# Attention with its keys ordered by token half, and three smaller changes to a fused two-layer kernel

## What was changed

The 256 keys of a batch are ordered by token half, and by source within each half, where they were ordered by source. The second key half is multiplied only with the second half of the queries: three score products per group where there were four, exponentials of 768 columns where there were 1,024, and a second pass of `values` of 256 columns where there were 512. The key projection has weights of 64 columns without the zero columns, in two products of 256 tokens each into the two halves of the partitions. Each key store reads 64 partitions with rows twice as long. The value copies are made in four pieces by halves of the partitions. In `body` some units stand elsewhere, and the last split of the keys is done in one piece. VectorE's first weight copy waits for all 11 expert loads where it waited for 5. The last result loads and the output stores are issued half by SP and half by ScalarE.

```diff
@@ -98,7 +98,7 @@
 
 
         qd = nc.dram_tensor("q_parts_by_row", [B, 3, HD, 2 * H0 * HQ], BF16, kind="Internal").ap()
-        kd = nc.dram_tensor("k_parts_by_row", [B, 6 * HD, G0 * 2, P], BF16, kind="Internal").ap()
+        kd = nc.dram_tensor("k_parts_by_row", [B, 6 * HD, G0, 2 * P], BF16, kind="Internal").ap()
         hd = nc.dram_tensor("rows", [T, D], F32, kind="Internal").ap()
 
         yd = nc.dram_tensor("results", [2 * T + NT * P, D], F32, kind="Internal").ap()
...
@@ -300,8 +301,8 @@
                 self.eng.wait_ge(self.s, self.dyn + self.n)
 
 
-        Q_SPLIT = [3, 3, 3, 3, 6, 6, 9, 9]
-        K_SPLIT = [1, 1, 1, 1, 6, 6, 9, 9]
+        Q_SPLIT = [3, 3, 3, 3, 6, 6, 8, 8]
+        K_SPLIT = [1, 1, 1, 1, 4, 4, 4, 4]
 
         def q_store(eng, b):
 
@@ -315,8 +316,10 @@
 
             eng.wait_ge(S["qk_split"], K_SPLIT[b])
             for j, r0, n in ((0, 0, 3), (1, 3, 2), (2, 5, 1)):
-                eng.dma_start(kd[b, HD * r0:HD * (r0 + n)].rearrange("(n d) g t -> (d g) n t", n=n),
-                              k_parts[:, j, P * b:P * (b + 1)].unsqueeze(1).to_broadcast([P, n, P])
+                at_b = HALF * (b // 4) + 2 * P * (b % 2)
+                eng.dma_start(kd[b, HD * r0:HD * (r0 + n)].rearrange("(n d) g x -> (d g) n x", n=n),
+                              k_parts[64 * (b // 2 % 2):64 * (b // 2 % 2) + 64, j, at_b:at_b + 2 * P]
+                              .unsqueeze(1).to_broadcast([64, n, 2 * P])
                               ).then_inc(k_out[b % 2], 16)
 
         def stack_load(sp, b, p):
...
@@ -345,16 +348,21 @@
         def toep_sem(h):
             return (0, EARLY_T) if h < EARLY_T else (1 + (h - EARLY_T) // 2, 2)
 
-        def results_in(sp, L):
+        def results_in(q, L, choices=(0, 1)):
 
             m, n = M[L], MOE[L]["tiles"]
-            sp.wait_ge(m["stored"][0], 16 * ((n + 1) // 2))
-            sp.wait_ge(m["stored"][1], 16 * (n // 2))
+            q.wait_ge(m["stored"][0], 16 * ((n + 1) // 2))
+            q.wait_ge(m["stored"][1], 16 * (n // 2))
             for b in range(0, B, 2):
-                for k in range(2):
-                    sp.dma_start(y_in[k][:, b:b + 2, :],
-                                 yd[T * k + P * b:T * k + P * (b + 2), :].rearrange("(b p) d -> p b d", p=P)
-                                 ).then_inc(m["gathered"][b // 2], 16)
+                for k in choices:
+                    q.dma_start(y_in[k][:, b:b + 2, :],
+                                yd[T * k + P * b:T * k + P * (b + 2), :].rearrange("(b p) d -> p b d", p=P)
+                                ).then_inc(m["gathered"][b // 2], 16)
+
+        def rows_back(q, b):
+
+            q.wait_ge(M[1]["combined"], 2 * (b - b % 2) + 3 + b % 2)
+            q.dma_start(out[b], x_sb[:, b, :]).then_inc(S["out_done"], 16)
 
         @block.sync
         def _(sp):
...
@@ -462,10 +470,9 @@
             sp.dma_start(sgu, a["sgu"]).then_inc(S["lay1_in"], 16)
             sp.dma_start(sdn, a["sdn"]).then_inc(S["lay1_in"], 16)
             rows_out(sp, 3)
-            results_in(sp, 1)
-            for b in range(B):
-                sp.wait_ge(M[1]["combined"], 2 * (b - b % 2) + 3 + b % 2)
-                sp.dma_start(out[b], x_sb[:, b, :]).then_inc(S["out_done"], 16)
+            results_in(sp, 1, (0,))
+            for b in range(0, B, 2):
+                rows_back(sp, b)
             sp.wait_ge(S["out_done"], 16 * B)
 
 
@@ -538,7 +545,7 @@
 
             def v_copy(b):
 
-                pool.wait_ge(S["v_copied"], 1 if b < 4 else 2)
+                pool.wait_ge(S["v_copied"], 4 if b < 4 else 8)
                 if b >= BUFS:
                     pool.wait_ge(S["pv_done"], 2 * (b - BUFS) + 2)
                 pool.tensor_copy(v_buf[:, b % BUFS, :, :, 0:HD], v_all[:, b]).then_inc(S["v_ready"], 1)
@@ -738,7 +745,7 @@
                                     ).then_inc(m["w1_staged"], 1)
 
                 dve.wait_ge(m["experts_found"], 1)
-                dve.wait_ge(expert_in, 16 * 5)
+                dve.wait_ge(expert_in, 16 * 11)
                 dve.wait_ge(S["h_out"], 16 * 4)
                 stage_w1(0, 0, True)
                 stage_w1(1, 1, True)
@@ -937,8 +944,8 @@
                 if b + 1 < B:
                     split_max(b + 1, (b + 1) % BUFS)
                 ahead(2, 0)
-                if b < 2:
-                    split(5, 2 * b, 2)
+                if b == 0:
+                    split(5, 0, 4)
                 if b > 0:
                     add_attention(b - 1)
                     count_in(b - 1)
@@ -1130,8 +1137,12 @@
             def v_out(i):
 
                 act.wait_ge(S["v_proj"], i + 1)
-                act.activation(v_all[:, 4 * i:4 * i + 4, :, :, :].rearrange("p b s g d -> p (b s g d)"), bk(2),
-                               ACT.Copy).then_inc(S["v_copied"], 1)
+                for s in range(2):
+                    for h in range(2):
+                        act.activation(v_all[64 * s:64 * s + 64, 4 * i:4 * i + 4, h, :, :]
+                                       .rearrange("p b g d -> p b (g d)"),
+                                       bk(2)[64 * h:64 * h + 64].rearrange("p (b s n) -> p b s n", b=4, s=2)[:, :, s, :],
+                                       ACT.Copy).then_inc(S["v_copied"], 1)
 
             copy_rows(act, 0, range(4))
             for u in UORDER[0:3]:
@@ -1145,7 +1156,7 @@
                 act.wait_ge(S["st_done"], 8 * b + g + 1)
                 if not (isinstance(b, int) and b == 0):
                     act.wait_ge(S["pv_done"], 2 * b - 1 + g // 4)
-                act.activation(p_buf[g], st_ps[g % 2][:, :, :].rearrange("p s n -> p (s n)"), ACT.Exp
+                act.activation(p_buf[g][:, 0:768], st_ps[g % 2][:, :, :].rearrange("p s n -> p (s n)")[:, 0:768], ACT.Exp
                                ).then_inc(S["exp_done"], 1)
 
             def copy_half(b, hh, first=False):
@@ -1180,8 +1191,8 @@
                     copy_oT(b - 1)
                 exps(b, 5)
                 exps(b, 6)
+                exps(b, 7)
                 copy_half(b, 0, b == 0)
-                exps(b, 7)
 
             v_out(0)
             for b in range(B):
@@ -1208,6 +1219,9 @@
                 store_y(h)
             copy_rows(act, 3)
             moe_scalar(act, 1)
+            results_in(act, 1, (1,))
+            for b in range(1, B, 2):
+                rows_back(act, b)
 
 
         def turn_rows(pe, n, batches=range(B), after=None):
@@ -1425,9 +1439,17 @@
             def project(u, c):
 
                 hf, m = divmod(u, 3)
-                w = wq[:, :, P * m:P * (m + 1)] if m < 2 else wk
-                ins = pe.matmul(bk(u), w[:, c, :], src(c)[:, HALF * hf:HALF * (hf + 1)],
-                                start=(c == 0), stop=(c == 3))
+                if m < 2:
+                    ins = pe.matmul(bk(u), wq[:, c, P * m:P * (m + 1)], src(c)[:, HALF * hf:HALF * (hf + 1)],
+                                    start=(c == 0), stop=(c == 3))
+                else:
+                    for i in range(2):
+                        at_i = HALF * hf + 2 * P * i
+                        ins = pe.matmul(bk(u)[64 * i:64 * i + 64, :]
+                                        .rearrange("p (x s t) -> p x s t", s=2, t=HQ)[:, :, 1 - c // 2, :],
+                                        wk[:, c, :],
+                                        src(c)[:, at_i:at_i + 2 * P].rearrange("p (x t) -> p x t", t=HQ),
+                                        start=(c % 2 == 0), stop=(c % 2 == 1))
                 if c == 3:
                     ins.then_inc(S["qk_proj"], 1)
 
...
@@ -1505,28 +1527,33 @@
                     pe.wait_ge(m_in[p], 48 * (b // BUFS + 1))
                 if b > 0 or g > 1:
                     pe.wait_ge(S["exp_done"], 8 * b + g - 1)
-                for s, f in ((0, 0), (0, 1), (1, 0), (1, 1)):
-                    ins = pe.matmul(st_ps[g % 2][:, s, 256 * f:256 * (f + 1)], k_stack[p][0:NQ, f, g, s, :],
+                for h, f in ((0, 0), (0, 1), (1, 1)):
+                    at_s = 256 * f if h == 0 else 0
+                    ins = pe.matmul(st_ps[g % 2][:, h, at_s:at_s + 256], k_stack[p][0:NQ, f, g, P * h:P * (h + 1)],
                                 q_stack[p][0:NQ, 512 * g:512 * (g + 1)].rearrange("p (h f c) -> p h f c", h=2, f=2)[:, :, f, :],
                                 start=True, stop=True)
                 ins.then_inc(S["st_done"], 1)
 
-            def values(b, hh, s):
+            def values(b, hh, h):
 
                 p = b % BUFS
-                if s == 0:
+                if h == 0:
                     pe.wait_ge(S["exp_done"], 8 * b + 4 * hh + 4)
                     if hh == 0:
                         pe.wait_ge(S["v_ready"], b + 1)
                         if b == 0:
-                            pe.wait_ge(S["v_copied"], 2)
+                            pe.wait_ge(S["v_copied"], 8)
                     if b > 0 or hh > 0:
                         pe.wait_ge(S["norm_done"], 2 * b + hh)
```

(51 more changed lines are left out.)

## The computation

```python
def _attend(q, k, v):                      # H = 32 heads of 8, 8 key heads, T = 128
    rel = pos[None, :] - pos[:, None]
    alibi = slopes[:, None, None] * rel
    bias = jnp.concatenate([alibi, alibi], axis=-1)
    delta = -rel
    ssm_mask = (delta >= 0) & (delta < 64)
    att_mask = (delta >= 0) & (delta < 32)
    mask = jnp.concatenate([ssm_mask, att_mask], axis=-1)
    scores = einsum('bhqd,bhkd->bhqk', q, k) / sqrt(8) + bias[None]
    scores = jnp.where(mask[None, None], scores, -inf)
    return einsum('bhqk,bhkd->bhqd', softmax(scores), v)
q = heads(concat([ssm_states, hidden_states]) @ Wq)
kcat = concat([heads(ssm_states @ Wsk), heads(hidden_states @ Wk)])    # 256 keys
vcat = concat([heads(ssm_states @ Wsv), heads(hidden_states @ Wv)])
x = x + attend(...) @ Wo
...
x = x + moe(layernorm(x))      # 16 experts, 2 chosen; later 8 experts, 2 chosen
```

## Where the time went without the edit

| what | value |
|---|---|
| time, median of 3 | 533.18 us |
| profiled execution: its own time, its span | 533.61 us, 531.7 us |
| busy: TensorE matmul, weight load, VectorE, ScalarE, GpSimd | 441.0, 300.0, 254.8, 189.4, 154.9 us |
| seventh exponential of two batches in a row starts | 118.25 and 133.37 us |
| one exponential of 128 x 1024 (32 in this tile) | 1,024 ns |
| two score products of 256 columns in a row (117.83 us) | 0.38 us |
| last expert load issued; time to landing of a load of its size | 189.66 us; 14.5 us |
| VectorE's first copies of expert weights start | 208.78 us |

### Profiler output for the unedited kernel

The page is one execution under the profiler, slowest core; times in us unless marked ns, Lnnn a source line. Parts: engine busy times, 40 slices in busy tenths (PEclk is TensorE's granted clock), DMA queues, the critical chain, the costliest instruction groups (busy, mean ns, idle before and its releaser), DMA issues.

```text
span 531.7 us, 7881 instructions
## 1 busy us (share of the span) xinstructions
PE 441.0 (83%) x2522; PEld 300.0 (56%) x2523; DVE 254.8 (48%) x704; ACT 189.4 (36%) x369; POOL 154.9 (29%) x152
## 2 busy tenths in 40 slices
PE   4958977988999821999999999999379797999960
PEld 1426834444554521899999998444166575556630
DVE  2616478567663366132214452469965611322215
ACT  0311555566667500333333332423013122444420
POOL 1000000000000103366666663029710375333330
PEclk9997899999999965999999999999757799999985
DMA  8585975477624698122222221980020144111117
GB/s 255 112 160 101 164 172 137 67 168 171 141 82 160 244 386 308 40 72 71 70 72 71 74 65 43 301 367 0 0 80 1 31 109 89 41 51 39 51 49 237
DMA packets 34020, 64.49 MB, mean 121 GB/s; under 512 B 12171, under 2 KB 26155, under 8 KB 31531
## 3 DMA queue, kind: packets, MB, share of 16 engines
q1 hardware_dynamic: 28806, 49.94, 33.0%
q0 software_dynamic: 5184, 14.16, 9.1%
HBM read 50.50 MB, written 13.39 MB: 120 GB/s over the span
## 4 chain that ended last, share of the span: by engine, by line
PE 68%; DVE 15%; DMA 5%; POOL 5%; issue 3%; ACT 2%; SPq 1%; POOLq 0%; DVEq 0%
PE st_ps L1345 14%; PE bank L1316 11%; PE bank L1527 5%; PE bank L1321 5%; PE st_ps L1395 4%; POOL wall L559 4%; DVE mx L879 3%; PE st_ps L1509 3%; DVE mx L883 3%; PE bank L1429 2%; PE bank L1416 2%; PE st_ps L1297 2%; PE bank L1440 2%; PE bank L1478 2%; PE bank L1332 2%
## 5 line engine op out<-in xcount | busy, mean ns | idle before, releaser
L1345 PE MATMUL st_ps<-wall,parts 128*128 (+1 forms) x340 | 86.7, 386 | 0.7 <-DVE parts L783 0.7
L510 POOL DMA_INDIRECT results<-parts,dst_row x54 | 53.9, 998 | 87.5 <-ACT parts L1092 87.5
L1345 PEld LDWEIGHTS st_ps<-wall,parts 128*128 128x128 f32 (+1 forms) x340 | 58.6, 190 | 13.6 <-issue 8.6
L1316 PEld LDWEIGHTS bank<-parts,h_sb 128*128 128x128 f32 x496 | 61.3, 195 | 3.3 <-ACT parts L1073 1.9
L1316 PE MATMUL bank<-parts,h_sb 128*128 128x128 f32 x496 | 61.8, 279 | 1.2 <-ACT parts L1073 1.2
L737 DVE COPY h_sb<-wall 128x1024 f32 x31 | 21.6, 696 | 71.9 <-PE bank L1316 70.8
L879 DVE TENSOR_REDUCE mx<-bank 128x2 f32<-128x448 f32 x64 | 38.4, 618 | 32.6 <-PE bank L1478 32.5
L504 POOL DMA_INDIRECT parts<-rows,src_row x31 | 42.4, 1369 | 27.2 <-DVE src_row L722 18.1
L1148 ACT ACTIVATE wall<-st_ps 128x1024 f32<-128x1024 f32 x32 | 32.8, 1024 | 26.6 <-PE st_ps L1509 26.6
L1509 PE MATMUL st_ps<-wall 118*128 118x256 bf16 x256 | 39.6, 277 | 0.1
L544 POOL COPY v_buf<-v_all 128x128 f32<-128x128 f32 x8 | 2.2, 291 | 123.5 <-PE bank L1527 84.2
(11 more groups left out here) (224 smaller groups left out, 753.2 us busy)
## 6 DMA issues: line engine op xcount, KB each, us to landing
wall<-in_w_moe SPq DMA_DIRECT2D x8, 1024.0 KB, 4.9
wall<-in_w_moe SPq DMA_DIRECT2D x2, 3072.0 KB, 14.3
wall<-in_w_moe SPq DMA_DIRECT2D x1, 4864.0 KB, 16.9
parts<-results SPq DMA_DIRECT2D x16, 256.0 KB, 4.7
wall<-k_parts_by_row SPq DMA_DIRECT2D x8, 384.0 KB
rows<-h_sb SPq DMA_DIRECT2D x8, 256.0 KB, 5.8
wall<-in_w_moe SPq DMA_DIRECT2D x1, 2048.0 KB, 14.5
wall<-in_q_rows SPq DMA_DIRECT2D x3, 512.0 KB
```

What stands on the lines that cost most here:

```text
L510: pool.indirect_dma_start(yd[:, :], bass.IndirectOffsetOnAxis(dst_row[:, t:t + 1], 0), y_sb[p], None).then_inc(m["stored"][p], 16)
L1316: ins = pe.matmul(bk(p)[:, P * i:P * (i + 1)], w1_now[p][:, w0:w0 + P], xTs[p][:, P * c:P * (c + 1)], start=(c == 0), stop=(c == KD - 1))
L1345: ins = pe.matmul(bk(6 + p)[:, 0:D], hidden[p][0:r, P * c:P * (c + 1)], weights[0:r, bass.ds(e, 1), w0:w0 + D].rearrange("p o n -> p (o n) ...
```

## Measured

Change in run time: -2.6%.

The changed kernel takes 519.67 us (median of 4 runs, 519.5 to 521.48); the kernel before, on the same chip, 533.41 us (532.95 to 536.5). The ratio is 0.9738, 95% interval 0.9695 to 0.9781: 2.6% faster. The profiled execution took 519.66 us, with a span of 517.8 us where it was 531.7 us.

The account below looks back on a forecast made before the run. In mid-attention TensorE and VectorE take turns as the limit, so the gain must come from TensorE. Start 2, attention 10 and end 1 us sum to 13 us, giving 520.5 us from 533.2; range 514 to 526.

Parts of the forecast that it names:

- the start: Before attention: paired half-width key products take 2.3 us less; about 2 us of it reaches the start of attention.
- the first batch: First batch of attention, which also waits for stack loads: 0.5 us gained.
- The saving of TensorE per batch: Middle of attention: shorter value passes and left-out score products save 1.7 us of TensorE per batch, 1.3 us net.
- the moved units: Attention batches: units placed elsewhere give back some of the wait for VectorE's maxima, within the 1.3 us net.
- VectorE's maxima: Attention batches: they limit about half of the period, so some of the 1.7 us TensorE saving is lost.
- Exponentials off the path: Middle of attention: cutting exponentials from 1,024 to 768 columns is mostly off the path; ScalarE computes about 10 of 15.1 us.
- Expert wait at zero: Behind attention: last expert load, issued at 189.7 us, lands in about 14.5; first weight copy at 208.8 us; gain zero.
- End, 1 us: Last result loads: two queues halve the 3.95 us issue, but the same bytes move; 1 us gained.
- The strongest rival: Key products run one after the other, batches wait 1.5 us for stack loads, expert wait binds: about 535 us; slower 0.03.

## Looking back

### Why the prediction was right, and where it was not

The total was forecast at 520.5 us and measured at 519.67 us, but the start and the first batch came out otherwise than forecast, and a part of the kernel that the forecast did not mention made up for them. (The forecast's own terms, 13 us off 533.2 us, give 520.2 us and not 520.5; nothing hangs on it.)

**Main cause.** The gain comes from the middle of attention. From the second to the last of the transposes of the maxima, of which each batch has one, six batches took 95.64 us before and 87.03 us after, 8.61 of the 13.9 us. Two parts of the change make it. With the left-out score, exponential and value work put back, that stretch is 89.67 us; with the old instruction order put back it is 90.53 us; with both put back it is 95.20 us, within 0.44 us of before. That whole kernel takes 533.71 us, no faster than before (533.35 us on the same chip); it keeps an earlier start of attention, by 3.57 us, and lost 3.31 us against before behind attention, where the code is the same. The other parts of the change (order of the keys, stores, last key split) are still in it, so they explain at most those 0.44 us of the six batches.

**The saving of TensorE per batch: mechanism right, net right, its makers not.** The forecast was 1.7 us of TensorE work per batch, of which 1.3 us would show. The prices held (a short value pass 0.64 us for 1.06, a score group 0.49 us for 0.60). In the last four of the six batches TensorE's busy time fell by 1.64 us per batch, and a batch went from 15.12 to a mean of 13.99 us, 1.13 us. The two batches ahead of them took 35.16 us before, not twice the 15.1 us that the forecast took for every batch, and 31.07 us after: nearly half of the 8.61 us was made there.

But the forecast put the gain down to the left-out work, with the moved units as a small help. Measured, the order is worth 3.5 us of the six batches and the left-out work 2.6 us when the other is in place, 5.5 and 4.7 us when it is not.

The forecast let VectorE's maxima take the difference between 1.7 and 1.3 us. In the last four batches TensorE waited 6.0 us for the maxima before and 3.9 us after, so this wait became shorter. In its place came 2.7 us for the stack load, which lands 7.0 to 8.7 us after its issue and in the kernel before had landed 0.9 to 1.4 us ahead of its reader, and 0.8 us for a copy of ScalarE. With the expert load moved behind the stack load, these four batches wait 0.4 us for it and take 13.42 us in the mean; another run with the changed kernel's code in this part took 13.68 us.

The load explains the overlap of the two parts only in part. TensorE waited 1.6 us for it with the work left out in the old order, and less than 0.2 us with all the work in the new order; and of the 2.0 us of overlap 1.2 us lie in the first two batches, where no kernel shows such a wait. What makes the rest stays open.

**Exponentials off the path: right.** With score product and full exponentials put back the kernel took 523.25 us and the six batches 88.30 us, 1.27 us more for 0.21 us of ScalarE in each of 48 groups, which is 10 us.

**The start: the mechanism was right, and what came behind it was missed.** Forecast were 2.3 us from the half-width key products and 2 us at the start of attention. The products saved 1.7 us, 0.9 at 1.2 GHz and 0.8 at 2.4 GHz, as a pair costs a little more than half; the stack loads were issued 2.04 us earlier, and the first score product started 2.69 us earlier, at 35.17 us. (In the seven kernels that have this start it came between 33.99 and 35.77 us.) The step that failed is that this would stay: the next two stretches, up to the first and the second transpose of the maxima, took 1.03 and 2.89 us more. TensorE ran at 1.2 GHz from about 34 to 40 us and from 47 to 64 us, where before it was 38 to 41 and 48 to 58 us. What the first of these costs is shown by the run with six filler products in TensorE's wait: the clock stays at 2.4 GHz, and the stretch takes 8.47 us where it was 10.84. For the second the runs show when it comes: with all the work in the old order (two kernels, the one before among them) the clock was back by 59 us, and with the work left out, the order changed, or both (six kernels) it was not back before 64 us. Why stays open. The second value projection, whose products are only 64 columns wide, starts before the clock has risen in the six; but so it does in the kernel before (57.53 us, with the clock back at about 58 us) and in the one with everything put back (53.99 us, back at about 55 us), so it is not enough as a cause. The Trainium skill says in "TensorE: Matmul & The Clock Gate", section "What's actually happening", that "the default state is throttled, and activity releases the throttle"; the traces agree that the clock is low at first (a full-width projection costs 1.40 us, and 0.90 us later), but here TensorE shown busy for 4.00 of 4.00 us, in four stretches one behind the other, was not released, and the measurement decides.

**First batch: wrong sign.** Forecast was 0.5 us less, measured 2.89 us more, by the clock as above.

**Expert wait at zero: right.** The last expert load was issued at 181.04 us and took 13.3 us, so it landed 6.5 us before the first weight copy, which started at 200.83 us and waited no more than before (1.07 us without a releaser in both).

**End, 1 us: right** (1.01 us).

**What nobody changed gave 4.94 us.** From VectorE's first weight copy to the last result store the instructions are the same, and this took 306.43 us before and 301.49 us after. Most of it is the clock: in the last 92 to 96 us of this part the same 368 products ran at a mean clock of 0.96 before and 1.00 after. Over the kernels of this study the part took 301.4 to 309.7 us. Without it, and without the 3.9 us lost between the first score product and the second transpose, the rest of the kernel gained 12.9 us: 2.69 at the start, 8.61 in the six batches, 0.57 up to the weight copy and 1.01 at the end. The forecast had 13 us. That the total agreed so closely was partly luck.

The strongest rival was a slower kernel: key products one after the other, and every batch waiting 1.5 us for its load. The key products ran together, but on the load it had a point: it did become a limit, with two waits of 1.4 us or less.

### What to carry to other kernels

Compare two traces at marks that both have, and put beside the total the stretch in which the change acts and its granted clock; a total that fits can be two errors that cancel. When a stage goes round in a loop, look for what arrives just in time before the change: a load that lands 0.9 us ahead of its reader becomes a limit when the loop gets 1.1 us shorter. Two parts that shorten the same batch need not add up; undo each alone and both together.

### What the runs showed of the hardware

Identical instructions differ by the clock more than many changes are worth. The kernel before took 536.63 us in a run with a mean granted clock of 0.896, and 526.98 us in one with 0.925, on another chip. The stretch behind attention, the same code in all eight kernels, took from 301.43 us (filler kernel) to 309.74 us (all put back). The Trainium skill, in "TensorE: Matmul & The Clock Gate", section "What's actually happening", puts the ramp penalty, the cost of the low clock ahead of its first rise, at under 1% of a typical kernel's span. The spread here, 8.3 us or 1.6% of 532 us, goes with falls of the clock behind attention and stands beside that cost.

A TensorE that the trace shows busy may stay at 1.2 GHz: from 48 to 64 us it was busy all the time in the changed kernel, in part with float32 products of 64 columns, and its clock stayed at 0.50.
